# A fused conv, mLSTM and mixture-of-experts kernel: the scatter of a segment's rows split in three, and the order of the late turns changed

## The chip, the cores and the metric

One NeuronCore of a Trainium2 chip runs the whole kernel. The metric is the device time of one execution in microseconds. The engines are PE (TensorE), DVE (VectorE), ACT (ScalarE), POOL (GpSimd) and SP (SyncE, which here only issues DMAs).

## The reference, cut to what matters

Three layers on a batch of 128 samples. B, T, J = 128, 128, 64; a sample has S = 128 + 77 = 205 tokens of 64 numbers.

```python
h = tok(x)            # layernorm, conv 5x3, relu, layernorm, conv 5x2, relu, layernorm, conv 5x2, relu,
                      # layernorm, @ out_w + out_b      -> (128, 128, 64)
h = concatenate([h, txt], axis=1)                     # (128, 205, 64)
h = h + attn(layernorm(h))   # mLSTM scan over the 205 tokens, rms norm
h = h + ffn(layernorm(h))

def ffn(x):                  # 16 experts, 2 per token, F = 128
    topk_vals, topk_idx = top_k(x @ gate_w + gate_b, 2)
    topk_w = softmax(topk_vals)
    out = relu(x @ w1[e] + b1[e]) @ w2[e] + b2[e]      # of the two experts e = topk_idx
    y = x + sum(topk_w * out)
    return layernorm(y) * gamma + beta
```

## The kernel before, in words

**Tiling.** The batch is cut in NG = 16 groups of 8 samples. The program is one software pipeline of TURNS = 22 turns, written out for each engine by hand; in turn t group t has its convolutions 1 and 2, group t-1 its convolution 3, group t-2 the projections and the scores of the attention, group t-3 the sums, the output norm and the gate logits. A group is also one segment of the expert stage: 1640 tokens, so 13 columns of 128 rows (`s.width`), 11 slots of four row tiles (`s.slots`) and one chunk of 13 columns. Slots are numbered through: segment s has the slots 11s to 11s+10, so segment 12 has 132 to 142, segment 13 has 143 to 153, segment 14 has 154 to 164.

**The expert stage of a segment.** `save` stores the tokens and logits of the group to DRAM, `load_segment` loads the logits and `load_rows` the rows. On DVE `choose` finds the two experts of each token and counts them, PE's `count` sums the counts over the partitions, `take_offsets` reads the sums, and `assign` makes the destination of each row (`slots_made`). POOL's `scatter` writes the rows to those places with two indirect DMAs per column, 26 for a segment. SP then loads one slot after another (`load_tile`), whose first load waits for the whole scatter. A step of PE (`expert_steps`, 12 places in a turn) multiplies one slot by w1, turns the next one, and multiplies the one before by w2; ACT evicts it (`evict`), DVE adds the bias (`bias_results`), SP stores it (`store_result`). When a segment's 11 slots are stored, POOL's `gather` fetches the results with 26 indirect DMAs into `got`, and the chunk is closed: `close_first` and `close_last` on DVE with `close_root` on ACT between them; SP stores it.

**The convolutions' lo parts.** A normed tensor of the convolutions is split in an f16 high part (ACT, `high(k)`, L1113) and an f16 low part (POOL, `low(k)`, L1396). Convolution k+1 on PE (L1510) waits for `low(k)`; `turn_result` (L1519) waits for `low(3)`. So POOL stands between ACT and PE four times a turn, in the order `low(2, t-1)`, gap A, `low(1, t)`, gap B, `low(0, t+1)`, gap C, `low(3, t-1)`, gap D.

**The planner.** `plan` puts scatters and gathers into the gaps: `room` is the number of indirect DMAs that a gap takes. Up to turn 15 the gather of an earlier chunk stands in gap A (26 DMAs) and the scatter of segment t-4 in gap B (26 DMAs). For t of 16 and more the order is: (16, A) gather 10; (16, B) scatter 12; (16, D) scatter 13; (17, A) gather 11; (17, D) scatter 14; (18, A) gather 12; (18, D) scatter 15; (19, A) gather 13; (20, A) gather 14; (20, B) gather 15. `plan` also puts the steps on places, and the loads of the expert weights: from slot 133 on a slot's weights have 12 buffers instead of 4, and two of a slot's four DMAs are issued by ACT behind its eviction of the same place (`ACT_WEIGHTS_AT`), the other two by SP. In turn 17 ACT issues at place 0 for the slots 134 to 139 (12 DMAs), then for one slot at place 1 and one at place 2, two at 3 and two at 4, and one each at 5 to 11.

**Order around the late turns.** For t up to 15 a chunk closes in mid-turn, after `bias_results(t, 6)` on DVE. From turn 16 on `close_first` stands at the end of the turn, after `bias_results(t, 11)`. ACT issues `save` and right behind it `load_segment`, which waits until the save has landed, ahead of `evict(t, 8)`. `count` stands behind the step of place 10 and `take_offsets` behind `bias_results(t, 10)`, for t of 16 to 18.

## Time and profile before

| | us |
|---|---|
| median of the timed runs (3) | 2164.64 |
| lowest and highest of them | 2164.54, 2166.36 |
| the profiled execution | 2160.37 |
| its span | 2158.5 |
| PE busy in the span | 1735.2 (80%) |
| DVE, ACT, POOL busy | 1419.9 (66%), 1219.3 (56%), 1124.5 (52%) |

The span falls into a start (about 0 to 410 us, without expert work), the turns 5 to 15 (to about 1655) and the late turns 16 to 21 without new convolutions. The page's line of the granted clock of PE reads `9899899999999899999898999989998866755555` in tenths over 40 slices: near full speed up to turn 15 and about half at the end.

### The profile page before, as it was taken

How to read it: one execution, taken by the hardware profiler on the slowest of the kernel's cores; microseconds unless marked ns; L12 is line 12 of the kernel's file. 1: busy time of each engine (PE TensorE's matmuls, PEld its weight loads, DVE VectorE, ACT ScalarE, POOL GpSimd, SP SyncE). 2: the span in 40 equal slices, each digit the busy share in tenths (PEclk: the TensorE clock that was granted, in tenths of full speed). 3: DMA queues.
4: the chain of work that ended last, by engine and by line, in shares of the span. 5: the costliest groups of instructions: out<-in, count | busy, mean ns of one | idle time of the engine just before them, and what ended most of it. 6: DMA issues, size and time to landing. Idle time of an engine off the chain costs nothing. (4 is left out here: it accounts for less than half of the span.)

```text
span 2158.5 us, 33167 instructions
## 1 busy us (share of the span) xinstructions
PE 1735.2 (80%) x9872; PEld 1010.0 (47%) x9872; DVE 1419.9 (66%) x3080; ACT 1219.3 (56%) x2741; POOL 1124.5 (52%) x1036
## 2 busy tenths in 40 slices
PE   4688999698989898998989898989898846766440
PEld 1234444355555555454545454545455534545430
DVE  3345676657686968787878787777777672644124
ACT  2346576566666758485857575766666634533220
POOL 3111111616575757575756565656565767074755
PEclk9899999899999999898999999989998866755555
DMA  4000010234444444453535354444444646354621
GB/s 162 15 18 18 1 46 20 79 96 115 127 125 113 140 121 131 113 139 98 154 95 158 99 146 110 132 116 136 110 133 119 167 114 188 102 168 129 174 74 47
DMA packets 308435, 234.59 MB, mean 109 GB/s; under 512 B 98272, under 2 KB 290656, under 8 KB 308128
## 3 DMA queue, kind: packets, MB, share of 16 engines
q1 hardware_dynamic: 259528, 191.34, 31.2%
q0 software_dynamic: 26624, 26.93, 5.2%
q10 hardware_dynamic: 22104, 14.21, 2.4%
q8 instruction: 79, 1.29, 0.3%
q14 instruction: 100, 0.82, 0.1%
HBM read 169.67 MB, written 62.66 MB: 108 GB/s over the span
## 5 line engine op out<-in xcount | busy, mean ns | idle before, releaser
L1510 PE MATMUL conv_bank<-act,w_hi 128*128 128x512 f16 x2400 | 757.2, 398 | 138.5 <-POOL act L1396 121.8
L1449 POOL DMA_INDIRECT xs_dram<-rows,slot x416 | 495.9, 1192 | 210.3 <-issue 127.0
L1396 POOL TENSOR_TENSOR act<-full,act 128x512 f16<-128x512 f32 x128 | 152.2, 1215 | 623.8 <-ACT act L1113 623.5
L1510 PE MATMUL conv_bank<-act,w_lo 128*128 128x512 f16 x1200 | 475.0, 396 | 0.0
L1466 POOL DMA_INDIRECT got<-es_dram,slot x390 | 400.0, 1026 | 133.6 <-issue 116.5
L1510 PEld LDWEIGHTS conv_bank<-act,w_hi 128*128 128x128 f16 x2400 | 238.2, 102 | 451.7 <-issue 111.0
L1510 PEld LDWEIGHTS conv_bank<-act,w_lo 128*128 128x128 f16 x1200 | 121.1, 101 | 158.7 <-issue 23.9
L1126 ACT ACTIVATE x_room<-conv_bank,cb 128x512 f32<-128x512 f32 x48 | 32.9, 686 | 247.9 <-PE conv_bank L1510 247.9
L1255 ACT ACTIVATE hid<-double,expert 128x128 f32<-128x128 f32 x584 | 165.8, 375 | 0.0
L1251 ACT ACTIVATE xT<-double 128x256 f32<-128x256 f32 x176 | 66.4, 377 | 175.6 <-PE double L1619 144.3
L953 DVE TENSOR_TENSOR o_tile<-o_tile,expert 128x256 f32<-128x256 f32 x146 | 108.8, 745 | 81.3 <-ACT o_tile L1260 73.0
L1619 PE MATMUL double<-expert,hid 128*128 128x64 f32 x1168 | 162.2, 286 | 0.0
L1619 PEld LDWEIGHTS double<-expert,hid 128*128 128x128 f32 x1168 | 155.3, 207 | 2.9
L1608 PE MATMUL double<-xT,expert 64*128 64x128 f32 x1168 | 111.6, 312 | 49.9 <-issue 29.6
L1106 ACT ACTIVATE h<-h,shift,rstd 128x128 f32<-128x128 f32 x256 | 101.9, 485 | 71.9 <-DVE shift L760 71.9
L1608 PEld LDWEIGHTS double<-xT,expert 64*128 64x128 f32 x1168 | 82.9, 199 | 112.5 <-issue 75.9
L1106 ACT ACTIVATE x_room<-x_room,shift,rstd 128x192 f32<-128x192 f32 x256 | 128.7, 598 | 6.6 <-DVE shift L760 6.6
L1092 ACT ACTIVATE lnv<-var,eps 128x8 f32<-128x8 f32 x64 | 20.1, 315 | 179.4 <-DVE var L754 179.3
L748 DVE BATCH_NORM_STATS2 stats<-x_room 128x6 f32<-128x192 f32 x256 | 77.2, 375 | 61.2 <-ACT x_room L1126 51.8
L1613 PE MATMUL double<-ident,x_tile 128*128 128x128 f32 x352 | 85.4, 328 | 31.2 <-DMA x_tile<-xs_dram 31.2
L765 DVE TENSOR_TENSOR full<-x_room,gam 128x1536 f32<-128x1536 f32 x32 | 64.2, 2007 | 66.0 <-ACT x_room L1106 66.0
L766 DVE TENSOR_TENSOR full<-full,bet 128x1536 f32<-128x1536 f32 (+1 forms) x64 | 95.5, 1493 | 2.2
(260 smaller groups left out, 3211.3 us busy)
## 6 DMA issues: line engine op xcount, KB each, us to landing
expert<-in_experts SPq DMA_DIRECT2D x560, 128.5 KB
x_tile<-xs_dram SPq DMA_DIRECT2D x176, 128.0 KB
es_dram<-o_tile SPq DMA_DIRECT2D x176, 128.0 KB
x_room<-in_x SPq DMA_DIRECT2D x16, 768.0 KB, 4.5
stream<-tok_dram SPq DMA_DIRECT2D x16, 768.0 KB
tok_dram<-tm SPq DMA_DIRECT2D x13, 576.0 KB
xs_dram<-rows,slot POOLq DMA_INDIRECT x416
got<-es_dram,slot POOLq DMA_INDIRECT x390
```

Source lines behind the costliest of these rows:

```text
L748: last = dve.bn_stats(stats[k][:, b, :], source(k, b))
L766: dve.tensor_tensor(full_of(k), full_of(k), gains(k, bet), ALU.add).then_inc(norm_ready[k], 1)
L953: dve.tensor_tensor(o[:, :, :], o[:, :, :], experts[WHICH[q]][:, :, 192:256], ALU.add).then_inc(expert_result_ready, 1)
L1106: last = act.activation(source(k, b), source(k, b), ACT.Identity, bias=shift[:, k, b:b + 1], scale=rstd[k][:, b:b + 1])
L1255: last = act.activation(hid[hidden % 2][:, n, :], tile[:, n % 2, 128 * (n // 2):128 * (n // 2) + 128], ACT.Relu, bias=experts[WHICH[hidden ...
L1396: last = pool.tensor_tensor(halves(k, 1)[:, w], full_of(k)[:, w], halves(k, 0)[:, w], ALU.subtract)
L1449: pool.indirect_dma_start(xs_dram[s.no % XR], bass.IndirectOffsetOnAxis(ap=slot[0:p, s.no % GR, m, col:col + 1], axis=0), rows[0:p, rows_a ...
L1466: pool.indirect_dma_start(got[BUFFER[c]][0:p, col - first, m, :], None, es_dram[s.no % ER][0:s.slots * QR], bass.IndirectOffsetOnAxis(ap=s ...
L1510: mm = pe.matmul(dst, wt[k][:, o:o + T], src[:, half, w_in, :, kh:kh + J], start=(n == 0), stop=(n == last_n))
L1608: mm = pe.matmul(tile[:, n % 2, at_:at_ + 128], wt[q, n, 0:128], xT[q, at_:at_ + 128], start=True, stop=True)
L1613: mm = pe.transpose(tile[:, 1, 256 + 128 * n:384 + 128 * n], x_tiles[turned_ % XRING][:, 2 * n:2 * n + 2, :].rearrange("p n f -> p (n f)") ...
L1619: mm = pe.matmul(tile[:, 0, 256 + 64 * n:320 + 64 * n], hid[result % 2][:, n, :], experts[WHICH[result]][:, n, 128:192], start=True, stop= ...
```

## The change

- `plan`: for t < 16 the scatter gets a room of its own, (4, 18, 4, 0) DMAs in the gaps A to D, and may start in gap A. A segment's scatter is then two columns in gap A behind the gather, nine in gap B and two in gap C, ahead of `low(3)`. The list for t of 16 and more is as before except for one entry: gather 12 moves from (18, A) to (17, C), ahead of scatter 14 at (17, D), because chunk 11 counts as closed at mid-turn.
- Weights of slots from 133 on: at most about three slots on two places. In turn 17 ACT issues for the slots 134, 135 at place 0, 136 at place 1, 137, 138 at 2, 139 at 3, 140, 141 at 4, 142 at 5, and so on. In turn 19 two slots each at places 0 to 2 instead of four at place 0. Within a place SP issues weights behind the slot loads and stores of that place.
- Chunks 10 and 11 close in mid-turn in the turns 16 and 17 (`close_first` after `bias_results(t, 6)`, `close_root` after `turned_copy`).
- `load_segment` stands behind `evict(t, 8)` for t of 16 to 18.
- `count` moves from behind the step of place 10 to behind that of place 9, ahead of the first scores, and `take_offsets` to behind `norm_gains(0)`, ahead of the first masks.

```diff
@@ -84,18 +84,20 @@
                     closes[t, pos] = c
-                    closed_at[c] = (t, 2 * pos if t < NG else 1 if pos == 0 else 4)
+                    closed_at[c] = (t, 2 * pos if t < NG + 2 else 1 if pos == 0 else 4)
                     finishes[(t, pos) if t > NG + 3 else (t + 1, 0)] = c
...
                 gap = "ABCD".index(point)
-                room = (26, 26, 0, 0)[gap] if t < NG else 26
+                room = 26
+                scatter_room = (4, 18, 4, 0)[gap] if t < NG else 26
                 work = moves.setdefault((t, gap), [])
...
                 def scatter():
-                    nonlocal room, seg_scatter
+                    nonlocal room, scatter_room, seg_scatter
+                    room = min(room, scatter_room) if t >= NG else scatter_room
                     while room > 1 and seg_scatter < len(segs) and ((segs[seg_scatter].routed - 1, 3) if segs[seg_scatter].routed > NG
-                                                                    else (segs[seg_scatter].routed, 1)) <= (t, gap):
+                                                                    else (segs[seg_scatter].routed, int(t >= NG))) <= (t, gap):
                         s = segs[seg_scatter]
@@ -126,11 +128,13 @@
                             chunk_gather += 1
-                if gap == 1 or t >= NG + 3:
+                if t >= NG and (gap == 1 or t >= NG + 3):
                     scatter()
                     gather()
+                elif t >= NG or gap == 0:
+                    gather()
+                    scatter()
                 else:
-                    gather()
                     scatter()
@@ -149,9 +153,9 @@
         else:
-            weight = after(None, max(LATE * PLACES, routed * PLACES, step_place[step_of[q]] - 6))
+            weight = (max(LATE * PLACES + (q - late_slot) * 2 // 3, routed * PLACES + (q - seg_of_slot[q].slot0) // 2, step_place[step_of[q]] - 6), 1 << 20)
             if before[q] is not None:
-                weight = max(weight, (out_place[before[q]] + 1, -1))
+                weight = max(weight, (out_place[before[q]] + 1, 1 << 20))
             if weight[0] >= (NG + 1) * PLACES:
@@ -448,8 +452,8 @@
                ("tm0", 3, token_rows_copied, 2, 1), ("tm1", 3, token_rows_copied, 2, 2), ("lg", 3, logits_ready, 1, 1), ("m8",),
-               ("v", 2, values_ready, 1, 1), ("q", 2, queries_ready, 1, 1), ("o", 2, act_step_done, 0, 0), ("c20", 0, relu_done[2], 2, 1), ("m9",),
-               ("sc0", 2, masked_scores_ready, 4, 1), ("sc1", 2, masked_scores_ready, 4, 2), ("m10",), ("ct_last",),
+               ("v", 2, values_ready, 1, 1), ("q", 2, queries_ready, 1, 1), ("o", 2, act_step_done, 0, 0), ("c20", 0, relu_done[2], 2, 1), ("m9",), ("ct_last",),
+               ("sc0", 2, masked_scores_ready, 4, 1), ("sc1", 2, masked_scores_ready, 4, 2), ("m10",),
                ("sc2", 2, masked_scores_ready, 4, 3), ("sc3", 2, masked_scores_ready, 4, 4),
@@ -1032,7 +1036,7 @@
                 bias_results(t, 6)
-                if (t, 1) in CLOSE and on(t):
+                if (t, 1) in CLOSE and t < NG + 2:
                     close_first(CLOSE[t, 1])
@@ -1050,6 +1054,8 @@
                     norm_gains(0, t + 1, norm_lo_ready[2], t)
+                for s in routed_at(t, True):
+                    take_offsets(s)
                 if on(t - 2):
@@ -1059,8 +1065,6 @@
                 bias_results(t, 10)
-                for s in routed_at(t, True):
-                    take_offsets(s)
                 if on(t - 2):
@@ -1073,7 +1077,7 @@
                 bias_results(t, 11)
-                if (t, 1) in CLOSE and not on(t):
+                if (t, 1) in CLOSE and t >= NG + 2:
                     close_first(CLOSE[t, 1])
@@ -1334,15 +1338,15 @@
                     turned_copy(t - 3)
-                if (t, 1) in CLOSE and on(t):
+                if (t, 1) in CLOSE and t < NG + 2:
                     close_root(CLOSE[t, 1])
...
                     save(act, t - 3)
-                    for s in routed_at(t, True):
-                        load_segment(act, s)
                 if on(t + 1):
...
                 evict(t, 8)
+                for s in routed_at(t, True):
+                    load_segment(act, s)
                 if on(t + 1):
@@ -1375,7 +1379,7 @@
                     high(3, t - 1, result_turned, t - 1)
-                if (t, 1) in CLOSE and not on(t):
+                if (t, 1) in CLOSE and t >= NG + 2:
                     close_root(CLOSE[t, 1])
@@ -1686,12 +1690,12 @@
                 expert_steps(t, 9)
+                for s in routed_at(t, True):
+                    count(s)
                 if on(t - 2):
...
                 expert_steps(t, 10)
-                for s in routed_at(t, True):
-                    count(s)
                 if on(t - 2):
```

## Rows read from the trace of the kernel before

**Rows 1.** Windows: length, busy us of PE, PEld, DVE, ACT, POOL; clock; DMA share; GB/s.
```profile
1067.00:1180.00 113.00, 103.05 (x619) 59.07 (x618) 90.08 (x192) 75.32 (x172) 70.50 (x63) 0.95 0.46 127
```

**Rows 2.** Windows of PE alone: length, PE busy, granted clock, DMA share, GB/s.
```profile
858.90:865.90 7.00, 0.00 (x0) 0.69 0.37 94
865.93:875.33 9.40, 9.40 (x30) 0.69 0.33 97
904.46:911.01 6.55, 6.55 (x32) 1.00 0.44 111
```

**Rows 3.** Waits of PE in 390:515, 515:630, 855:970: total us, times, longest.
```profile
PE conv_bank L1510 <- POOL act L1396: 12.0, 1, 12.0
PE conv_bank L1510 <- POOL act L1396: 6.5, 1, 6.5
PE conv_bank L1510 <- POOL act L1396: 7.0, 1, 7.0
```

**Rows 4.** Timeline of POOL, one steady turn: start us, us, instruction [idle before it].
```profile
818.78 4.17 POOL L1396 TENSOR_TENSOR act<-full,act 128x512 f16<-128x512 f32 x3 [8.20 <-ACT act L1113]
823.12 1.82 POOL L1449 DMA_INDIRECT xs_dram<-rows,slot  x1 [0.16 <-issue]
861.69 0.99 POOL L1449 DMA_INDIRECT xs_dram<-rows,slot  x1 [0.30 <-issue]
862.70 3.17 POOL L1396 TENSOR_TENSOR act<-full,act 128x512 f16<-128x512 f32 x3
865.84 2.25 POOL L1396 TENSOR_TENSOR res<-full,res 128x512 f16<-128x512 f32 x2
932.29 4.18 POOL L1396 TENSOR_TENSOR act<-full,act 128x512 f16<-128x512 f32 x3 [6.91 <-ACT act L1113]
```

**Rows 5.** Timeline of ACT in that turn: high(0) and high(3).
```profile
847.19 1.69 ACT L1113 ACTIVATE act<-full 128x512 f16<-128x512 f32 x3
863.46 1.17 ACT L1113 ACTIVATE res<-full 128x512 f16<-128x512 f32 x2
```

**Rows 6.** Timelines of DVE and SP in that turn.
```profile
862.67 5.71 DVE L953 TENSOR_TENSOR o_tile<-o_tile,expert 128x256 f32<-128x256 f32 x1 [1.02 <-ACT o_tile L1260]
863.89 0.82 SPq L639 DMA_DIRECT2D x_tile<-xs_dram  x2
```

**Rows 7.** Timelines of POOL and PE in turn 3, which has no scatter.
```profile
304.31 3.21 POOL L1396 TENSOR_TENSOR act<-full,act 128x512 f16<-128x512 f32 x3 [20.64 <-ACT act L1113]
323.12 1.07 PE L1519 MATMUL double<-ident,res 128*128 128x128 f16 x16 [1.09 <-POOL res L1396]
```

**Rows 8.** Windows over the close of chunk 10, columns as in rows 1.
```profile
1761.99:1770.51 8.52, 0.61 (x8) 0.00 (x0) 8.28 (x10) 0.00 (x0) 6.97 (x6) 0.50 0.41 122
```

**Rows 9.** Timelines of ACT and PE around the start of turn 17.
```profile
1770.55 0.31 ACT L1099 ACTIVATE y_rstd<-y_var,eps 128x13 f32<-128x13 f32 x1 [14.91 <-DVE y_var L972]
1785.10 0.89 ACT L1202 ACTIVATE arena<-arena 128x820 f32<-128x820 f32 x1 [13.46 <-issue]
1787.90 2.73 PE L1569 MATMUL double<-st,vt 77*64 77x77 f32 x24 [14.36 <-ACT arena L1133]
```

**Rows 10.** Timelines of POOL and DVE in turn 17: gather 11's last, forget gates.
```profile
1831.23 0.98 POOL L1466 DMA_INDIRECT got<-es_dram,slot  x1 [0.31 <-issue]
1836.57 1.01 DVE L774 SCALAR_TENSOR_TENSOR arena<-arena 128x820 f32<-128x820 f32 x1 [4.35 <-ACT arena L1182]
```

**Rows 11.** Timelines of PE: second step of place 8, turns 17 and 18.
```profile
1857.53 1.23 PE L1608 MATMUL double<-xT,w_lo 64*128 64x128 f32 x8 [4.83 <-issue]
1961.95 1.23 PE L1608 MATMUL double<-xT,expert 64*128 64x128 f32 x8 [7.17 <-issue]
```

**Rows 12.** Timelines of SP, POOL, PE: slot 142 stored, scatter 14, slot 154 turned.
```profile
1877.83 0.43 SPq L646 DMA_DIRECT2D es_dram<-o_tile  x1
1890.07 1.01 POOL L1449 DMA_INDIRECT xs_dram<-rows,slot  x1 [57.85 <-DVE slot L937]
1942.76 0.69 PE L1613 MATMUL double<-ident,x_tile 128*128 128x128 f32 x2 [3.30 <-DMA x_tile<-xs_dram]
```

## The prediction

> **What bounds the kernel now.** I read the windows first, one per turn. A turn with all stages takes 113.5 us (from one `low(1)` to the next, 818.78 to 932.29 [rows 4]), and in a window of 113.0 us PE is busy for 103.05, DVE for 90, ACT for 75 and POOL for 70 [rows 1]. So PE bounds these turns with some 10 us of each to be had. PE's waits say what they are: at the start of each turn conv 1 waits for POOL's L1396, which is `low(0)`: 12.0 us at the start of turn 5, 6.5 at turn 6 and 7.0 at each of the nine starts of turns 7 to 15 [rows 3], where the first, the second and one of the nine stand. The same stretch in windows shows a second price. After the 7.0 us of idleness the granted clock is 0.69, a mix of 2.4 and 1.2 GHz, and the 30 matmuls of the first third take 9.40 us, where those of the last third take 6.55 at 1.00 [rows 2]: 2.85 us more.
>
> The timeline of POOL says why `low(0)` is late [rows 4]. `low(1)` ends at 822.95, then 26 scatter DMAs run without a pause from 823.12 to 862.68, 1.52 us each, and `low(0)` follows at once at 862.70. ACT had its input ready at 848.88 [rows 5]. So the scatter keeps `low(0)` for 13.8 us, of which PE feels 7.0. POOL has time elsewhere: it is idle for 8.20 and 6.91 us before `low(1)` [rows 4].
>
> The late turns are bounded otherwise: PE waits for ACT behind weight loads and a chunk's close, and for scatters [rows 9, 11, 12].
>
> **The three-part scatter.** It removes and adds no instruction, it moves eight DMAs per turn.
> - Gap A gets 4 scatters behind the gather: 4 x 1.52 = 6.1 us. The first waits for `assign` of the same turn, which DVE finishes ahead of the stats of conv 1, so before ACT can release `low(1)`; what is queued behind it is `low(1)`. The cover is the idleness of 6.91 to 8.20 us, so I take 0. Without the cover `low(1)` and `low(0)` would come up to 6.1 us later.
> - Gap B keeps 18: 27.4 us, from 823.1 to 850.5. `low(0)`, whose input is ready at 848.88, runs 850.5 to 853.7. PE is free for conv 1 at 858.9, so 5.2 us are left over and the wait of 7.0 goes, with the clock's 2.85.
> - Gap C gets 4 behind `low(0)`: to 859.8, ahead of ACT's `high(3)` at 864.63 [rows 5], so `low(3)` starts at 864.6 and not at 865.84. Cost 0.
>
> What is late next? PE ends conv 1's first third 6.55 us after 858.9 and a step of about 1.1 us later, at 866.5, asks for `low(3)`, ready at 866.9: 0.4 us. Turn 3, which has no scatter and in which `low(0)` follows `high(0)` directly, shows this very state: no wait of conv 1, and 1.09 us of wait in `turn_result` [rows 7]. But now `low(0)` overlaps DVE where DVE works without a break on the way to `high(3)`. The nearest row for what that costs is L953 [rows 6]: one addition of 256 elements per partition takes 5.71 us while POOL runs `low(0)` and `low(3)`, 3.17 + 2.25 [rows 4]. Low bound 0.4 us per turn; high bound 0.4 + 3.2, the whole of `low(0)`, = 3.6. I take 1.5, nearer to the 1.09 of turn 3, where the same overlap is in the number.
>
> A page of the Trainium skill speaks against the change here: "SBUF — State Buffer", section "Who interferes with whom", says that a DVE instruction with two SBUF inputs and a GpSimd instruction that reads SBUF exclude each other for a whole instruction. The 5.71 us row agrees. By the rule held to the letter, every `low(0)` would take its whole time from DVE in the new place, as case C below has it.
>
> The first slot of the next segment is loaded when the scatter has landed. Today SP issues it at 863.89 [rows 6], 1.2 us after POOL's last DMA. Now it can issue at 861.0, and PE wants the tile at 865.4 rather than 875.3, so the load has 4.4 us instead of 11.4. I take 0, and as upper bound 7.0 us of waiting (a load that used all of its 11.4).
>
> Sum for the eleven starts of turns 5 to 15: waits 12.0 + 6.5 + 9 x 7.0 = 81.5; clock 11 x 2.85 = 31.4; back 11 x 1.5 = 16.5. Net **-96 us**. Bounds: 0.4 per turn gives -108; 3.6 gives -73; 3.6 and a tile late by 7.0 less the 3.6 that it hides gives -36.
>
> **The late turns.**
> - *Closes of chunks 10 and 11 in mid-turn, and the weights.* At the start of turn 17 ACT waits 14.91 us for DVE's close of chunk 10 (8.5 us of DVE [rows 8]), then 13.46 us in the issue of 12 weight DMAs, and PE waits 14.36 for what comes after [rows 9]. Now the close is gone from here and 4 DMAs remain, 4.5 us. ACT should reach `turned` about 15 us earlier. What it gives back: the weights of the slots 136 to 139 come at places 1 to 3; their sum over places 0 to 3 is nearly the same, and part lies beside PE's steps.
> - But DVE takes its instructions in order. In turn 17 it now stops after `bias_results(17, 6)` until gather 11 has landed, and behind it stand the gates, the scans and the routing of segment 14. Gather 11 ends on POOL at 1832.2, and POOL has no gap before it to come earlier. With landing and the 8.5 us of close the gates start at about 1843.5, where they started at 1836.57 [rows 10], and later still if scatter 13 is. So the 15 us won before are spent waiting, and +7 is added. In turn 16 DVE waits for gather 10 likewise. The close itself is not repeated at the end of the turn: -8.5. Net at the end of turn 17: I take -4, bounds -15 and +8.
> - *Logits behind the eviction, and counts.* PE waits 4.83 and 7.17 us at the second step of place 8 in turns 17 and 18, while ACT waits for the save to land [rows 11]. That goes. What is late next is DVE's `choose`, which follows the same eviction and now waits some 2 to 3 us for the logits. -4 in turn 17 is part of the -4 above (the DVE chain decides), -7 to -9 in turn 18 with the earlier counts.
> - *Gather 12 ahead of scatter 14.* It waits for the store of slot 142, issued at 1877.83; scatter 14 starts at 1890.07, after 57.85 us in which POOL had nothing [rows 12]. The gather is 26 x (0.98 + 0.31) = 33.5 us [rows 10], from about 1880 to 1914, so scatter 14 starts 24 us later against its own readiness. Slot 154 is turned at 1942.76 after 3.30 us of wait, most of which was SP's queue (SP now loads slots ahead of weights). Some 5.7 us are slack: 1890.07 + 39.5 + 1.2 and a few us of load reach 1934, the step wanted it at 1939.5. So PE turns slot 154 some 24 - 5.7 - 3.3 = 15 us later than before, seen from a slot list of the same time, and 11 with the -4 above. Where gather 12 stood in turn 18 POOL had time, so nothing comes back for it.
> - From slot 154 on: -8 in turn 18 (above), then scatter 15, the steps and the gathers 14 and 15 as before.
>
> Late turns: -4 + 15 - 8 = +3; SP's order of loads ahead of weights may give 1 back. **+2**, bounds -20 (DVE's waits are short, and scatter 14 is not what PE waits for) and +25 (the -4 and -8 don't come).
>
> **Sum.** 2160.4 (profiled execution, span 2158.5 + 1.9) - 96 + 2 = 2066. The median of the timed runs is 4.3 us above the profiled one, so **2070 us**.
>
> **The rivals.**
> - A (0.52): as computed, 2070, own range 2052 to 2088.
> - B (0.12): the late turns gain too, 20 us: 2050. For it: the 57.85 us of idle POOL, and PE's 14.36 that goes. Against: gather 11's end, which no edit moves.
> - C (0.18): the wait moves to DVE. `low(0)` takes 3.2 us of DVE in each turn, as `low(0)` and `low(3)` together take 5.3 of it now [rows 6], and PE waits 3.6 in `den` and `turn_result`: -73 + 2, so 2093. Against: 1.09 in turn 3.
> - D (0.05): the first slot's tile is late by up to 7.0 besides: -36 + 2, so 2130.
> - E (0.08), the other side: the last four scatters stand behind `low(0)`, which waits for ACT's `high(0)`. If `low(0)` goes later than 850.5 in the new rhythm, the segment's last rows, SP's first load and PE's first step slip with it in each of 11 turns. It decides from 8.4 us of PE wait per turn (9.9 won less 1.5); at 11 us it is +29, with the late +2: 2195. For it: the tile has 4.4 us in place of 11.4. Against: the 5.2 us of room behind gap B.
> - F (0.05): it does not do what it says: conv 1 had a second condition that falls together with `low(0)`, so the wait stays and is named otherwise: 2165. Against: turn 3, where conv 1 doesn't wait.
>
> Faster by over 0.2% (4.3 us, about what a measurement of this kernel tells from nothing): A + B + C + D = 0.87; within: 0.05; slower: 0.08. The range holds A, B and C: 2045 to 2108, with 0.18 left out.
>
> **What would show it.** Right: turns of about 105 us in the windows; no wait of conv 1 for L1396 in turns 5 to 15, and a granted clock near 1.00 in its first third; `low(0)` starting right behind its `high(0)`, some 5 us ahead of PE; `turn_result` waiting 0.5 to 3 us for `low(3)`; DVE in turn 17 idle for gather 11 ahead of a close; POOL going from gather 12 into scatter 14 without a pause, and slot 154 waiting over 10 us. Wrong: turns of 108 us or more (C, D), with the wait at `den` or at the first slot's tile; slot 154 not waiting (B).

## The result and the profile after

| | before | after |
|---|---|---|
| median of the timed runs, us | 2164.59 (4 runs) | 2137.56 (4 runs) |
| ratio, with its 95% interval | 1 | 0.9879 (0.9851 to 0.9908) |
| span of the profiled execution, us | 2158.5 | 2135.4 |
| PE busy in the span, us | 1735.2 | 1738.0 |

The change gains 27 us, where 94 were forecast; 2137.6 lies 30 us above the range. PE is busy slightly longer than before, though it executes the same matmuls.

The landmarks of the two profiled executions say where the gain is. `low(2)` of turn 16 (group 15) starts at 1639.87, before at 1675.32: the steady turns gained 35.4. Scatter 13 starts at 1732.90, before at 1761.01 (28.1 left), and the spans end 23.1 apart. So the steady turns gave 35 us where 96 were forecast, and the late turns took 12 back where 2 were forecast.

**Steady turns.** After the change conv 1 no longer waits. In the changed kernel nearly all line numbers stand 4 higher (conv 1 is L1514). These are PE's waits in the changed kernel, 437 to 1640 us (total, times, longest):

```profile
PE double L1538 <- DVE arena L828: 22.4, 9, 2.5
PE double L1612 <- issue: 16.5, 10, 1.7
PE double L1573 <- ACT arena L1137: 12.5, 10, 1.3
PE double L1523 <- POOL res L1400: 7.3, 6, 1.2
PE double L1612 <- ACT o_tile L1264: 7.1, 11, 0.7
```

The row of [rows 3] (7.0 in each turn) is gone. In its place stands L1538, the attention's denominator product `den`, which waits 2.5 us in each of nine turns for DVE's normalizer (L828). `turn_result` (L1523) waits 1.2 in six turns and `sums` (L1573) 1.3 in ten. The `issue` row stood in the kernel before too, with the same 16.5.

The windows of PE add the second half. The columns are length, PE busy (matmuls), granted clock, DMA share and GB/s. First eight turns, each counted from one `den` to the next with its wait, of the kernel before and then of the changed kernel:

```profile
627.59:1534.02 906.43, 827.08 (x4937) 0.95 0.46 125
618.48:1504.32 885.84, 827.91 (x4937) 0.95 0.47 128
```

A turn falls from 113.3 us to 110.7 on average. All of it is idle time of PE, 57.9 us in place of 79.4; the busy time of the same 4937 matmuls has not changed, and neither has the mean clock. So of the 9.88 us that went at conv 1, 2.57 are kept: 4.35 of the 7.03 us of waiting stand elsewhere, and all of the 2.85 us of clock.

The changed kernel has two kinds of turn, of 110.3 (one of 109.8) and of 111.3 us. Here are the stretches of a turn before, except for the wait and the first third of conv 1, which are in [rows 2]; then those of a turn of 110.3 (951.23 to 1061.55), and then those of a turn of 111.3 (839.92 to 951.23):

```profile
854.80:858.90 4.10, 4.10 (x29) 1.00 0.62 114
875.33:885.28 9.95, 8.30 (x104) 1.00 0.15 44
885.28:897.61 12.33, 12.33 (x53) 0.86 0.54 148
953.73:959.35 5.62, 5.62 (x29) 0.70 0.72 143
959.35:965.90 6.55, 6.55 (x32) 1.00 0.41 115
965.90:978.41 12.51, 9.69 (x103) 0.86 0.34 94
978.41:990.67 12.26, 12.26 (x53) 0.87 0.49 139
842.41:846.45 4.04, 4.04 (x29) 1.00 0.56 105
846.45:853.00 6.55, 6.55 (x32) 1.00 0.58 144
853.00:867.09 14.09, 9.86 (x103) 0.83 0.36 98
867.09:880.37 13.28, 13.28 (x52) 0.80 0.47 127
```

| stretch of a turn | before | turn of 110.3 | difference | turn of 111.3 | difference |
|---|---|---|---|---|---|
| wait for `low(0)` | 7.03 | 0 | -7.03 | 0 | -7.03 |
| first third of conv 1 | 9.40 at 0.69 | 6.55 at 1.00 | -2.85 | 6.55 at 1.00 | -2.85 |
| `den` to the last transposition before conv 1 | 4.10 at 1.00 | 2.49 of wait, 5.62 at 0.70 | +4.01 | 2.49 of wait, 4.04 at 1.00 | +2.43 |
| end of the first third to the next conv block | 9.95 at 1.00 | 12.51 at 0.86 | +2.56 | 14.09 at 0.83 | +4.14 |
| that block | 12.33 at 0.86 | 12.26 at 0.87 | -0.07 | 13.28 at 0.80 | +0.95 |
| rest of the turn | 70.70 | 70.88 | +0.18 | 70.86 | +0.16 |
| sum | 113.51 | 110.31 | -3.20 | 111.31 | -2.20 |

The 9.88 us of the prediction are there to the hundredth. But 6.7 come back in the one turn and 7.7 in the other, 7.3 on average, where it put 1.5. Half clock was not removed. It stands behind other pauses now, and not always behind the same one: `den` waits 2.49 us in nine turns, and the stretch behind it runs partly at half clock in five of them and at 1.00 in the other four, where the later stretches run at the lower clocks of the last column.

Why `den` waits is to be seen in the timelines of the changed kernel (start, us, instruction, idle before it):

```profile
945.35 3.58 DVE L755 TENSOR_TENSOR spread<-stats 128x16 f32<-128x16 f32 x1
945.72 3.18 POOL L1400 TENSOR_TENSOR act<-full,act 128x512 f16<-128x512 f32 x3
953.73 2.47 PE L1538 MATMUL double<-arena,total 128*128 128x410 f32 x4 [2.49 <-DVE arena L828]
971.74 1.63 PE L1573 MATMUL double<-st,vt 77*64 77x77 f32 x24 [1.15 <-ACT arena L1137]
975.04 1.23 PE L1612 MATMUL double<-xT,expert 64*128 64x128 f32 x8 [1.67 <-issue]
```

`low(0)` runs 945.72 to 948.90. Under it stands L755 of DVE, an addition of 16 elements per partition that takes 0.17 us elsewhere and 3.58 here: it ends with the third of POOL's three instructions. That is so in each of the nine turns. Its record begins 0.37 us ahead of `low(0)`; why it had not ended by then the trace does not show. The normalizer stands behind it on DVE, so it comes 3.4 us later, of which 0.9 was slack. In the kernel before the same 3.2 us fell on an L953 that nobody waited for [rows 6].

**Late turns.** Timelines of the changed kernel, in the order of time:

```profile
1678.72 1.89 DVE L965 TENSOR_TENSOR got<-got,gate 128x1664 f32<-128x1664 f32 x1 [10.47 <-DMA got<-es_dram,slot]
1706.70 0.61 PE L1597 MATMUL double<-counts,before 128*128 128x16 f32 x2 [7.15 <-DVE counts L912]
1739.74 2.74 PE L1573 MATMUL double<-st,vt 77*64 77x77 f32 x24 [3.48 <-ACT arena L1137]
1802.80 1.89 DVE L965 TENSOR_TENSOR got<-got,gate 128x1664 f32<-128x1664 f32 x1 [19.03 <-DMA got<-es_dram,slot]
1811.28 0.31 ACT L1103 ACTIVATE y_rstd<-y_var,eps 128x13 f32<-128x13 f32 x1 [10.05 <-DVE y_var L976]
1813.49 1.23 PE L1612 MATMUL double<-xT,w_lo 64*128 64x128 f32 x8 [9.36 <-issue]
1843.33 1.01 POOL L1470 DMA_INDIRECT got<-es_dram,slot  x1 [41.98 <-DMA es_dram<-o_tile]
1849.01 0.17 DVE L941 TENSOR_TENSOR slot<-row_i,high_i 128x13 uint32<-128x13 uint32 x1
1879.42 1.01 POOL L1453 DMA_INDIRECT xs_dram<-rows,slot  x1 [0.30 <-issue]
1915.35 0.69 PE L1617 MATMUL double<-ident,x_tile 128*128 128x128 f32 x2 [33.18 <-DMA x_tile<-xs_dram]
```

In turn 16 DVE stands 10.5 us for gather 10 ahead of its mid-turn close, and PE 7.2 behind it for the counts. At the start of turn 17 PE waits 3.5 instead of 14.4 [rows 9]. In mid-turn 17 DVE stands 19.0 us for gather 11, ACT 10.1 behind DVE, and PE 9.4 behind ACT at the step where it waited 4.8 before [rows 11]. Then comes the largest: scatter 14's destinations are ready at 1849.2, POOL has begun gather 12 six microseconds earlier, as soon as slot 142 is stored, and starts the scatter at 1879.4. PE stands 33.2 us for slot 154 [rows 12: 3.30].

### The profile page after: what moved, and what is told of

The parts are those of the page before. It is cut to its first block and busy times, and to the rows that moved or that the text cites. A ratio compares the mean times of both kernels' runs of the same rounds, so it can differ in the third digit from the quotient of the medians.

```text
span 2135.4 us, 33167 instructions
## 1 busy us (share of the span) xinstructions
PE 1738.0 (81%) x9872; PEld 1023.4 (48%) x9872; DVE 1426.3 (67%) x3080; ACT 1219.7 (57%) x2741; POOL 1117.4 (52%) x1036
## 5 line engine op out<-in xcount | busy, mean ns | idle before, releaser
L1514 PE MATMUL conv_bank<-act,w_hi 128*128 128x512 f16 x2400 | 738.3, 390 | 57.0 <-POOL act L1400 40.3
L1453 POOL DMA_INDIRECT xs_dram<-rows,slot x416 | 488.9, 1175 | 208.7 <-issue 161.6
L1514 PE MATMUL conv_bank<-act,w_lo 128*128 128x512 f16 x1200 | 465.4, 388 | 0.0
L1514 PEld LDWEIGHTS conv_bank<-act,w_hi 128*128 128x128 f16 x2400 | 235.1, 100 | 356.5 <-issue 91.1
L1514 PEld LDWEIGHTS conv_bank<-act,w_lo 128*128 128x128 f16 x1200 | 118.9, 99 | 152.4 <-issue 12.7
L1623 PE MATMUL double<-expert,hid 128*128 128x64 f32 x1168 | 170.2, 296 | 0.0
L1623 PEld LDWEIGHTS double<-expert,hid 128*128 128x128 f32 x1168 | 165.6, 219 | 2.3 <-issue 1.1
L1612 PE MATMUL double<-xT,expert 64*128 64x128 f32 x1168 | 120.1, 330 | 39.7 <-issue 24.2
L1612 PEld LDWEIGHTS double<-xT,expert 64*128 64x128 f32 x1168 | 89.8, 215 | 104.7 <-issue 69.2
L957 DVE TENSOR_TENSOR o_tile<-o_tile,expert 128x256 f32<-128x256 f32 x146 | 62.0, 425 | 77.3 <-ACT o_tile L1264 77.2
L1400 POOL TENSOR_TENSOR res<-full,res 128x512 f16<-128x512 f32 x32 | 36.5, 1159 | 144.9 <-ACT res L1117 144.9
L769 DVE TENSOR_TENSOR full<-x_room,gam 128x1536 f32<-128x1536 f32 x32 | 64.2, 2005 | 66.1 <-ACT x_room L1110 66.1
```

Of the source, the lines that this page charges most:

```text
L769: c.link(dve.tensor_tensor(full_of(k), whole(k), gains(k, gam), ALU.mult))
L1400: last = pool.tensor_tensor(halves(k, 1)[:, w], full_of(k)[:, w], halves(k, 0)[:, w], ALU.subtract)
L1453: pool.indirect_dma_start(xs_dram[s.no % XR], bass.IndirectOffsetOnAxis(ap=slot[0:p, s.no % GR, m, col:col + 1], axis=0), rows[0:p, rows_a ...
L1514: mm = pe.matmul(dst, wt[k][:, o:o + T], src[:, half, w_in, :, kh:kh + J], start=(n == 0), stop=(n == last_n))
L1612: mm = pe.matmul(tile[:, n % 2, at_:at_ + 128], wt[q, n, 0:128], xT[q, at_:at_ + 128], start=True, stop=True)
L1623: mm = pe.matmul(tile[:, 0, 256 + 64 * n:320 + 64 * n], hid[result % 2][:, n, :], experts[WHICH[result]][:, n, 128:192], start=True, stop= ...
```

## The experiments

Each ran in five rounds against the kernel before, the changed kernel in four. "Against X" is the difference of two ratios times 2161 us.

| kernel | median, us | ratio to before | a steady turn, us |
|---|---|---|---|
| changed kernel | 2137.6 | 0.9879 (0.9851 to 0.9908) | 111.3, 110.3 |
| scatter_only | 2119.5 | 0.9802 (0.9779 to 0.9826) | 111.5, 110.3 |
| late_only | 2172.8 | 1.0049 (1.0035 to 1.0064) | as before |
| low0_third | 2115.7 | 0.9791 (0.9771 to 0.9811) | 109.1 |
| g12_back | 2112.7 | 0.9778 (0.9756 to 0.9799) | as changed |
| closes_end | 2120.5 | 0.9812 (0.9792 to 0.9832) | as changed |
| no_count | 2110.6 | 0.9757 (0.9734 to 0.9781) | as changed |
| no_logits | 2122.5 | 0.9813 (0.9785 to 0.9841) | as changed |
| weights_old | 2110.5 | 0.9771 (0.9746 to 0.9796) | as changed |
| shift_early | 2122.4 | 0.9815 (0.9797 to 0.9833) | 112.7 |
| split_20 | 2102.8 | 0.9726 (0.9707 to 0.9745) | 109.2 |
| split_22 | 2085.8 | 0.9657 (0.9634 to 0.9679) | 105.4, 108.6 |
| mix_22 | 2072.1 | 0.9587 (0.9566 to 0.9608) | as split_22 |
| shift_split_20 | 2071.8 | 0.9584 (0.9565 to 0.9603) | 105.2, 106.9 |
| best_mix | 2058.6 | 0.9528 (0.9512 to 0.9544) | as shift_split_20 |

**The two halves of the change.** scatter_only is the kernel before with the four scatter edits of `plan`; late_only is the changed kernel with these four undone:

```diff
-                room = (26, 26, 0, 0)[gap] if t < NG else 26
+                room = 26
+                scatter_room = (4, 18, 4, 0)[gap] if t < NG else 26
...
```

> The kernel before with the three-part scatter alone; all edits of the late turns are left off. Theory 1 (the two halves of the change are independent, and the late edits cost time): the start of turn 16 comes 35.4 us earlier than in the kernel before (as in the changed kernel, 1675.32 to 1639.87), and the late turns then run as before: 2164.6 - 35.4 = 2129 us, 8 us faster than the changed kernel's 2137.6. Theory 2 (the late turns absorb the gain by themselves, whatever their edits, since POOL's gathers and the last scatters set the end): 2137 us or more. Theory 3 (the late edits gain and the scatter alone gives less): over 2140 us.

> The kernel before with the edits of the late turns alone; the scatter stays in one part in gap B. The changed kernel minus scatter_only says that these edits cost 15 to 18 us. Theory 1 (the two halves are independent): 16 us slower than the kernel before, ratio 1.007 to 1.008. Theory 2 (the late edits cost only because the front gets there 35 us earlier, before POOL and the stores are ready): within 4 us of before.

The scatter alone is worth 43 us, 7 more than the 35.4 of the steady turns and 10 more than theory 1 had it. The late edits cost 17 on top of it (0.9879 against 0.9802) and 11 against the kernel before. So theory 1 holds in sign both times: they cost time by themselves. Whether they cost more when the front comes earlier stays open, since the 6 us between the two figures lie within the intervals.

**DVE under `low(0)`.** low0_third leaves two of the three columns' lo parts of `low(0)` out:

```diff
-                for w in range(COLS[k]):
+                for w in range(1 if k == 0 and i > 0 else COLS[k]):
```

> The changed kernel, but low(0) of the turns computes one of its three columns, so the lo parts of two columns are left out. Theory 1 (low(0) in its new place holds DVE's work on PE's path for its whole length): L755, 3.58 us per turn in the changed kernel, falls to about 1.3; the wait of 2.5 us at den falls to about 0.3, the half clock behind it (1.6 us) goes, and shift, exponent and turned come 2.2 us earlier too, so a turn falls from 111.2 to 107 or 108 us: 11 x 3.5 = 38 us less, about 2099 us. Theory 2 (behind the old wait stands another chain of DVE and ACT of some 111 us per turn, with or without the lock): the den wait goes but the turn stays within 1 us of 111.2, the time is 2127 or more.

Timelines of low0_third, the same place:

```profile
1038.65 1.50 DVE L755 TENSOR_TENSOR spread<-stats 128x16 f32<-128x16 f32 x1
1039.02 1.09 POOL L1400 TENSOR_TENSOR act<-full,act 128x512 f16<-128x512 f32 x1
1044.95 1.65 PE L1538 MATMUL double<-arena,total 128*128 128x410 f32 x4 [0.41 <-DVE arena L828]
```

and eight of its turns, as above:

```profile
608.58:1481.35 872.77, 827.00 (x4936) 0.95 0.48 130
```

L755 falls by 2.1 with `low(0)` and the wait of `den` by 2.1, so the lock is shown. The time falls by 19 (0.9791 against 0.9879), half of what theory 1 expected: a turn is 109.1, 1.6 less than the mean of 110.7. One reason is that the waits of `turn_result` and `sums` stay (12.1 and 13.1 us over the turns), for both PE and the chain behind them came earlier by the same 2 us. The other is the clock. PE's busy time is 827.0 us once more: with the pause at `den` gone its stretch runs at 1.00, and half clock stands behind the later pauses. So the lock is not the cause of all that came back.

**Gather 12.** g12_back undoes one edit, which takes gather 12 back to gap A of turn 18:

```diff
-                    closed_at[c] = (t, 2 * pos if t < NG + 2 else 1 if pos == 0 else 4)
+                    closed_at[c] = (t, 2 * pos if t < NG else 1 if pos == 0 else 4)
```

> The changed kernel with one edit undone: gather 12 stands in gap A of turn 18 again, behind scatter 14. In the changed kernel the slot numbers of scatter 14 are ready at 1849.2, gather 12 holds POOL from 1843.33 to 1879.12, scatter 14 ends at 1912.1 and PE waits 33.2 us for slot 154's tile (until 1915.35). Theory 1 (gather 12's place is what keeps turn 18): scatter 14 runs 1849.3 to 1882, the wait falls from 33.2 to about 3 us, and the time falls by 20 to 30 us, to 2108 to 2118. Theory 2 (what is won at slot 154 is lost again at the routing of segment 15 or at the gathers that now come late): the wait goes but the time falls by under 10 us, 2128 or more.

Timelines of g12_back:

```profile
1850.07 1.00 POOL L1453 DMA_INDIRECT xs_dram<-rows,slot  x1 [48.44 <-DVE slot L941]
1892.95 0.69 PE L1617 MATMUL double<-ident,x_tile 128*128 128x128 f32 x2 [7.36 <-DMA x_tile<-xs_dram]
```

The scatter starts when its destinations are ready, and PE waits 7.4 us instead of 33.2. The time falls by 22. This one entry of the list costs at least as much as all late edits together (17), within the intervals.

**The other late edits**, each undone in g12_back. closes_end: `close_first` and `close_root` of chunks 10 and 11 at the end of the turn.

```diff
-                if (t, 1) in CLOSE and t < NG + 2:
+                if (t, 1) in CLOSE and on(t):
...
-                if (t, 1) in CLOSE and t >= NG + 2:
+                if (t, 1) in CLOSE and not on(t):
```

> As g12_back, and the closes of chunks 10 and 11 stand at the end of turns 16 and 17 again, on DVE and ACT. In the changed kernel DVE waits in mid-turn 10.5 us (turn 16) and 19.0 us (turn 17) for the gathers of those chunks, and PE waits 7.1 us for the counts in turn 16 behind the first. Theory 1 (the mid-turn close costs more than it gives): the 7.1 us and part of the 19.0 come back, the 15 us wait of ACT at the start of turn 17 returns: 0 to 10 us faster than g12_back. Theory 2 (the prediction's own step: the close at the end of turn 16 costs the start of turn 17 15 us): about 8 us slower than g12_back (+15 - 7).

It is 7.3 us slower than g12_back, as theory 2 had it, but the two intervals just overlap. In its trace PE waits 9.1 us for ACT's eviction and 5.4 at `sums` around the start of turn 17, where g12_back has 3.5 at `sums`. So DVE's long mid-turn stops are probably the smaller evil.

no_count puts `count` behind the step of place 10 and `take_offsets` behind `bias_results(t, 10)` again; no_logits puts the fetch back behind the save:

```diff
@@ no_count @@
-                for s in routed_at(t, True):
-                    count(s)
                 if on(t - 2):
                     for n in range(2):
                         scores(t - 2, n)
                 expert_steps(t, 10)
+                for s in routed_at(t, True):
+                    count(s)
@@ no_logits @@
                     save(act, t - 3)
+                    for s in routed_at(t, True):
+                        load_segment(act, s)
...
                 evict(t, 8)
-                for s in routed_at(t, True):
-                    load_segment(act, s)
```

> The kernel of g12_back with the counts of late segments (PE's count, DVE's take_offsets, the PSUM place) back behind the second pair of scores and behind the normalizer. In g12_back PE waits 14.0 us for DVE's L912 at three counts, 7.2 of them in turn 16 and 6.3 in turn 18. Theory 1 (the earlier count makes PE wait for DVE's routing, for nothing): 5 to 12 us faster, 2101 to 2108. Theory 2 (the slots of the segments are what these turns wait for, so an earlier count pays back at the slot's tile): 0 to 10 us slower.

> The kernel of g12_back with ACT's fetch of a late segment's logits and rows back directly behind the save, ahead of root and of the eviction of place 8. Theory 1 (the prediction's step: the fetch waits for the save to land, and PE waits 4.8 and 7.2 us behind ACT in turns 17 and 18): 5 to 12 us slower, 2118 to 2125. Theory 2 (the fetch behind the eviction comes later, DVE waits 1 to 6 us for the logits, and PE for DVE's counts, so it costs what it gives): within 4 us of g12_back, or faster.

weights_old takes the two `weight` lines of `plan` back, and mix_22 does the same together with no_count in the kernel of split_22 (below):

> The kernel of g12_back with the places of the late weights as in the kernel before (plan's two weight lines undone, so SP and ACT issue them at the old places). The late edits without gather 12 come out some 7 us below scatter_only's time, of which the mid-turn closes give about 8 and the logits' place some 7. Theory 1 (the spread weights cost 5 to 10 us, the rest of that sum): 2103 to 2108. Theory 2 (the prediction's step: 12 weight DMAs are back in ACT's way at the start of turn 17, 13.5 us against 4.5): 5 to 10 us slower, 2118 to 2123.

> The kernel of split_22 with the places of the late weights as before (weights_old) and the late counts as before (no_count). Theory 1 (the three edits lie at different places and add up): split_22's 2085.8, less 2 for the counts, and less what weights_old shows against g12_back: 2070 to 2085. Theory 2 (both act on the same chain of turn 17): no sum, within 3 us of split_22.

Undoing the counts shows -5 us, the weights -2, the logits +8, and each interval overlaps that of g12_back: none is settled alone. My expectation that the sum of the late edits left 8 us for the weights did not come out. But both together, in the faster kernel, are worth 15 (0.9587 against 0.9657, intervals apart), where the two single figures add up to 6. Whether they act together or the kernel of split_22 is what makes the difference stays open; the intervals of the single ones are wide enough to cover the difference. With old weights PE waits 12.5 us at the start of turn 17 and 24.1 for slots' tiles, with the spread ones 3.5 and 39.1: what one gives, the other takes.

**The place of `low(0)`.** The next four ask what came back besides the lock at L755. All start from g12_back. split_22 and split_20 change one tuple, shift_early moves one call on DVE, shift_split_20 does both:

```diff
@@ split_22, split_20 @@
-                scatter_room = (4, 18, 4, 0)[gap] if t < NG else 26
+                scatter_room = (4, 22, 0, 0)[gap] if t < NG else 26    # split_20: (4, 20, 2, 0)
@@ shift_early @@
+                if on(t - 1):
+                    norm_shift(3, t - 1)
                 if on(t - 2):
                     normalizer(t - 2)
                 bias_results(t, 10)
                 if on(t - 2):
                     mask(t - 2, 2)
                     mask(t - 2, 3)
-                if on(t - 1):
-                    norm_shift(3, t - 1)
```

> The kernel of g12_back (the changed kernel with gather 12 back in turn 18), its scatter split 4, 22, 0 DMAs over gaps A, B, C instead of 4, 18, 4: low(0) starts four DMAs later, by about 5.4 us, at what is 951.1 in the changed kernel's turn, when DVE has the normalizer behind it (L828 would end near 950.2). Theory 1 (low(0) locks DVE out for its whole length, so its place against DVE's chain sets the price): L755 is 0.17 again, the den wait of 2.5 and the 1.6 of half clock behind it go; the lock falls on the masks and weigh, so shift comes at 952 to 954.5 instead of 955.4 and ACT, low(3) and turned come 1 to 3 us earlier. A turn falls from 111.2 to 106 to 108 us, the time by 35 to 55 us, to 2058 to 2078. Theory 2 (the chain of DVE and ACT behind it sets the turn, wherever the lock falls): the den wait goes and the waits of turn_result and of sums grow by as much: 2105 or more. Theory 3 (low(0) is now late for conv 1, which wants it at about 955.3): conv 1 waits again and half clock returns: 2100 or more, with conv 1's wait on L1400 in the table.

Windows of PE in split_22: eight turns, then the first third of conv 1 in two of them (columns as above):

```profile
615.62:1474.88 859.26, 820.70 (x4937) 0.97 0.48 132
839.27:847.49 8.22, 8.22 (x30) 0.79 0.38 110
946.54:953.10 6.56, 6.56 (x30) 1.00 0.41 122
```

and its timelines:

```profile
934.76 0.17 DVE L755 TENSOR_TENSOR spread<-stats 128x16 f32<-128x16 f32 x1
943.31 3.18 POOL L1400 TENSOR_TENSOR act<-full,act 128x512 f16<-128x512 f32 x3
944.79 2.78 DVE L769 TENSOR_TENSOR full<-h,gam 128x1024 f32<-128x1024 f32 x1 [2.32 <-issue]
946.54 0.60 PE L1514 MATMUL conv_bank<-act,w_hi 128*128 128x512 f16 x2 [1.95 <-POOL act L1400]
```

Theory 1's mechanism holds: with `low(0)` four DMAs later L755 takes 0.17, and `den`, `turn_result` and `sums` no longer wait (0.4 us once in eleven turns), though no edit touched the last two. The lock now costs 1.55 (L769, 1.23 elsewhere), the rest of it under a pause in which DVE waits for ACT anyway. But conv 1 waits 1.95 again, which was the sign of theory 3, and the 2085.8 us lie above theory 1's 2058 to 2078. Behind this same wait the first third of conv 1 runs at 1.00 in three turns (the third row), which take some 105.5, next to the 105.1 that the prediction's sum gives (113.5 - 9.88 + 1.5); in six others it meets half clock (the second row), and these take 107 to 109. The mean is 107.4. Against the changed kernel PE's idle time in eight turns falls from 57.9 to 38.6 us and its busy time from 827.9 to 820.7.

> The kernel of g12_back with norm_shift of norm 3 ahead of the normalizer on DVE instead of behind the last two masks. In the changed kernel ACT idles 5.5 us for that shift (L764 at 955.36), and it stands at the head of the chain high(3), low(3), turn_result and stats(2), root, turned. Theory 1 (this chain sets the second half of what the gain gives back: waits of 1.2 at turn_result, 1.3 at sums, half clock behind them): ACT's L1110 starts near 950.5, the gains 2.3 us earlier; both waits go, den pays 0.7: a turn falls from 111.2 to 108 to 109, the time by 20 to 35 us, to 2078 to 2092. Theory 2 (those waits come from elsewhere, from low(3)'s own lock of DVE or from ACT's order): the time stays within 8 us of g12_back's 2112.7, or rises by up to 8 for the 0.7 at den.

Windows of PE in shift_early, eight turns and then the stretch behind `den`, and PE's row:

```profile
608.82:1508.82 900.00, 853.24 (x4937) 0.93 0.46 126
948.54:956.40 7.86, 7.86 (x29) 0.50 0.71 156
```

```profile
948.54 3.10 PE L1538 MATMUL double<-arena,total 128*128 128x410 f32 x4 [2.98 <-DVE arena L828]
```

My theory 1 was wrong here. Both waits went, as it said, and the kernel became 8 us slower than g12_back. `den` waits 0.5 longer, and behind it PE runs 7.86 us at 0.50, where the changed kernel ran 5.62 at 0.70 or 4.04 at 1.00. Over eight turns PE's idle time is 11.2 us less than in the changed kernel and its busy time 25.3 us more. Removing two short waits behind the pause gained less than the clock cost once the pause was longer.

> The kernel of g12_back with the scatter split 4, 20, 2: low(0) starts two DMAs earlier than in split_22, where conv 1 still waited 1.95 us for it, a turn took 105.4 us and the lock fell on the gains (L769 2.78 us rather than 1.23, behind DVE's wait for ACT). Theory 1 (the price depends on what DVE instruction of two SBUF inputs stands on the path under low(0)): conv 1's wait goes (-1.95), the lock falls on the shift of norm 3 (L764) and weigh, shift and ACT's L1110 come up to 2.5 us later, of which low(3) has some 1.5 us to spare: a turn within 1.5 us of 105.4, the time 2070 to 2100. Theory 2 (den is hit again, L828 under the first part of low(0)): the den wait and half clock come back, a turn of 108 or more, 2110 or more.

> The kernel of split_20 with the shift of norm 3 ahead of the normalizer on DVE, as in shift_early. Theory 1: now nothing on PE's path lies under low(0) (masks and weigh alone), neither den nor conv 1 nor turn_result waits: a turn of 103 to 104 us, 15 to 25 us faster than split_22's 2085.8 (2060 to 2070). Theory 2 (the order of DVE costs den as much as it gives, as shift_early alone was 8 us slower than g12_back): not faster than split_20.

split_20 removes conv 1's wait, and `low(0)` falls on L957 and the masks and ends on the shift of norm 3, L764. DVE's rows:

```profile
941.69 1.31 DVE L957 TENSOR_TENSOR o_tile<-o_tile,expert 128x256 f32<-128x256 f32 x1
944.36 0.66 DVE L764 SCALAR_TENSOR_TENSOR shift<-spread,rstd 128x8 f32<-128x8 f32 x1
```

They take 0.42 and 0.15 elsewhere, so the shift comes some 1.4 us late. `turn_result` waits 1.5 and `sums` 1.3 in every turn, 109.2 in all, worse than split_22 by 15 us. That is outside what theory 1 allowed, and `den`, which theory 2 named, does not wait. With the shift out of the way the same split gives 105.2 to 106.9. So the order that cost 8 us at one place of `low(0)` gains 31 at another (0.9584 against 0.9726). shift_split_20's window of PE, eight turns, and its timelines:

```profile
619.19:1465.95 846.76, 811.37 (x4936) 0.98 0.49 134
```

```profile
1040.97 4.98 POOL L1400 TENSOR_TENSOR act<-full,act 128x512 f16<-128x512 f32 x3
1042.05 1.72 DVE L828 TENSOR_TENSOR arena<-arena 128x820 f32<-128x820 f32 x1
```

Theory 1's gain comes at its low edge, 16 us on split_22 where it had 15 to 25, its turn of 103 to 104 does not, and its reason holds only in part: `low(0)` still reaches L828 (1.72 instead of 1.01), so that `den` waits 0.8, and this time POOL waits too. Its three instructions take 4.98 instead of 3.18, beside the scan of DVE that was running, L828 and the L957 behind it.

> The kernel of shift_split_20 (2071.8) with the late weights and the late counts at their old places, as in mix_22, which was 13.7 us faster than split_22. Theory 1 (steady turns and late turns add up): 2055 to 2062. Theory 2 (the late turns of the faster front wait for POOL's gathers, so the 13.7 shrink): 2064 or more.

best_mix is `low(0)` at 20 DMAs, the shift early, gather 12, counts and weights as in the kernel before, and the mid-turn closes and the logits' place as changed. At 2058.6 us it is 4.7% faster than the kernel before and 3.6% than the changed one, and the two sets of edits add up within the intervals (12 us here, 15 in mix_22).

## Why the prediction was wrong

- **Conv 1's wait and its half clock, -9.88 per turn:** right, 7.03 and 2.85 as read from [rows 2, 3]. Gap A and gap C at nothing and the slot's tile in time were right too: in 437 to 1640 us PE has no wait of a convolution, and one of 2.8 us for a tile.
- **"Back 1.5 per turn", bounds 0.4 to 3.6: this step failed.** It measured 7.3, of which 4.35 are waits and 2.95 busy time, so clock. The mechanism of the waits was named (`low(0)` takes DVE's time where DVE is on the path), but its value was taken from turn 3. There `low(0)` meets the same addition (L751, now L755), but begins 1.2 us ahead of it, and DVE comes through between POOL's instructions:

```profile
305.55 0.93 DVE L751 TENSOR_TENSOR spread<-stats 128x16 f32<-128x16 f32 x1
306.59 0.95 DVE L753 TENSOR_TENSOR gap<-gap 128x8 f32<-128x8 f32 x1
```

Together that is 1.5 us longer than the 0.17 each takes alone; in the steady turns of the changed kernel the first alone is 3.4 longer. The high bound went by the length of `low(0)`, 3.2, for the waits alone. Rival C had the right place, and "Wrong: turns of 108 us or more, with the wait at `den`" was its sign; its 2093 lacked the clock.
- **"The clock gives 31.4 back": this term failed as well.** Conv 1's first third did get its 2.85, but over eight turns PE's busy time went from 827.1 to 827.9 us: the clock gave nothing. The prediction had measured this price at conv 1 and did not charge it at the places to which the waits moved. low0_third says the same from the other side, for there the wait of `den` goes as well and PE's busy time is 827.0.
- **"What is late next is `turn_result`":** 1.2 us in six turns was right, but the first to be late was `den`.
- **Late turns, +2, bounds -20 to +25:** 17, inside the bounds and wrong by 15. The wait at `sums` at the start of turn 17 fell by 10.9 (forecast 15). DVE's stop for gather 11 came (19.0). Missed: the stop for gather 10 makes PE wait 7.2 for the counts, because `count` was moved ahead of two scores; I had passed turn 16 over with "likewise". Missed as well: ACT stops behind DVE in mid-turn 17, so the 4.8 that the logits' move should remove became 9.4.
- **Gather 12 ahead of scatter 14:** the mechanism was right and the price too small, 15 forecast and 22 measured. The scatter starts 30 us after its readiness, not 24: its destinations were ready 41 us earlier than before, most of it from the steady turns, but the store of slot 142, which gather 12 waits for, came only 38 us earlier, and the gather held POOL for 36 us instead of 33.5. The idle time of POOL that spoke for rival B is where gather 12 stood.
- **The late sizes:** -7 to -9 for the logits agrees with no_logits' +8, whose interval does not settle it.

The rule of the Trainium skill that the prediction weighed ("SBUF — State Buffer", "Who interferes with whom": with two SBUF inputs on DVE and a GpSimd instruction that reads SBUF, the one that comes second is blocked for the whole instruction) agrees with L755's 3.58 us and with POOL's 4.98 in the other direction as far as one engine waits for the other. The 3.58 are three instructions of POOL and not one, and in turn 3 the same addition waited for less. The prediction held the rule against the change and then took a value of half its size.

The page "TensorE: Matmul & The Clock Gate" of the Trainium skill, section "What's actually happening", says that the engine's clock has two states set by how busy it has been, and that the slow one follows an idle stretch. The rows agree as to the two states, and 0.50 stands behind 2.98 us of wait in shift_early. The length of one wait does not decide it: behind 2.49 us at `den` and behind 1.95 at conv 1 the rows show both states, and low0_third has half clock with no wait over 1.7.

## What to carry to other kernels

Clock that comes back behind a removed wait can be lost again behind other pauses: here 7.0 us of wait and 2.85 of clock went at conv 1 in a turn, and PE's busy time over eight turns stayed at 827 us. In shift_split_20, where PE is idle for 35 us in eight turns and not 58, it is 811. Compare PE's busy time and idle time over whole turns, with the same count of matmuls, before a gain of clock is booked. When an instruction of POOL moves, list the DVE instructions with two inputs in SBUF (the rule cited above) that will run under it and follow who waits for each; with the shift early, two scatters more before `low(0)` made a turn of 112.7 us one of 105.2 to 106.9. And look at each engine that stands in order behind an early "wait for the gather": behind the mid-turn stops PE waited 7 us for the counts and 9 for ACT, though at the turn's end the same closes probably cost more still.

## What the runs showed of the hardware

- Three POOL instructions issued back to back held a DVE instruction of 0.17 us for all three (3.58) in nine turns of nine; with one of them it was 1.50. It need not be so: in turn 3 of the kernel before the same instruction took 0.93 under the same three, and the next but one 0.95. What decides it no run here shows. In shift_split_20 both engines were slowed: POOL's three took 4.98, and L828 and L957 beside them 1.72 and 1.31 instead of 1.01 and 0.42.
- The same wait was followed by either clock. Behind 2.49 us the next stretch of 29 matmuls took 5.62 us at 0.70 in five turns of nine (rows of one) and 4.04 at 1.00 in the other four; behind 1.95 us the first third of conv 1 took 6.56 at 1.00 in three turns, and met half clock in six (8.22 at 0.79 in the row of one). Behind 2.98 us it was 7.86 at 0.50.
- Half clock came back with no long wait near it: in the eight turns of low0_third no wait of PE is over 1.7 us, and the mean clock is 0.95, as in the kernel before with its 7.0.
